# A DLRM tower on eight cores: 11 lookups and 15 gathered tables in place of 12 and 14, and weight loads at other points of the queue

**Profiler page.** The page is one execution under the profiler, slowest core; times in us unless marked ns, Lnnn a source line. Parts: engine busy times, 40 slices in busy tenths (PEclk is TensorE's granted clock), DMA queues, the critical chain, the costliest instruction groups (busy, mean ns, idle before and its releaser), DMA issues.

```text
span 75.1 us, 2023 instructions; the slowest of 8 cores (69.9 to 75.1 us)
## 1 busy us (share of the span) xinstructions
PE 63.0 (84%) x864; PEld 55.9 (74%) x864; DVE 37.2 (50%) x85; ACT 31.5 (42%) x53; POOL 33.1 (44%) x36
## 2 busy tenths in 40 slices
PE   5992999999989999964557997499749999999990
PEld 6890778999879999763536995488527888999750
DVE  4249996509999989920699600000380000760310
ACT  1689550757059399061349227300054003141411
POOL 5287888787547888878564875000000000000000
PEclk9999999999999999999655599999996599999999
DMA  0699999988958977992299621000000000000000
GB/s 5 180 222 275 301 262 302 314 335 183 244 125 168 312 175 220 312 386 98 41 254 345 225 59 61 9 0 9 9 0 0 0 9 0 9 4 0 0 9 1
DMA packets 4195, 10.25 MB, mean 137 GB/s; under 512 B 1165, under 2 KB 1818, under 8 KB 4186
## 3 DMA queue, kind: packets, MB, share of 16 engines
q1 hardware_dynamic: 3000, 8.01, 34.7%
q0 software_dynamic: 896, 1.84, 10.4%
q10 hardware_dynamic: 290, 0.27, 1.9%
HBM read 10.12 MB, written 0.00 MB: 135 GB/s over the span
## 4 chain that ended last, share of the span: by engine, by line
PE 80%; issue 8%; DVE 7%; ACT 2%
PE l_ps L352 14%; PE work_ps L352 13%; PE l_ps L364 10%; PE l_ps L418 10%; PE gram_ps L387 8%; PE work_ps L364 5%; PE l_ps L401 3%; DVE hot L570 3%; PE l_ps L446 3%; PE l_ps L373 3%; PE l_ps L431 3%; PE work_ps L431 3%; PE work_ps L373 2%; DVE turned L586 2%; PE work_ps L440 1%
## 5 line engine op out<-in xcount | busy, mean ns | idle before, releaser
L301 POOL DMA_INDIRECT rows<-table,gather_ids x28 | 32.1, 1148 | 12.2 <-issue 6.5
L570 DVE TENSOR_SCALAR hot<-lids 128x512 fp32r<-128x512 f32 x48 | 17.3, 429 | 8.2 <-PE l_ps L364 4.1
L576 DVE TENSOR_TENSOR table_hl<-table,table_hl 128x1024 fp32r<-128x1024 f32 (+1 forms) x11 | 12.3, 1152 | 1.6 <-issue 1.6
L472 ACT ACTIVATE table_hl<-table 128x1024 fp32r<-128x1024 f32 (+1 forms) x11 | 11.2, 1019 | 4.1 <-DMA table<-table 3.6
L476 ACT ACTIVATE emb<-l_ps 128x256 f32<-128x256 f32 x8 | 5.6, 696 | 12.5 <-remote 5.9
L352 PE MATMUL l_ps<-hot,table_hl 128*128 128x256 f32 x61 | 10.7, 325 | 0.0
L352 PEld LDWEIGHTS l_ps<-hot,table_hl 128*128 128x128 f32 x61 | 9.3, 221 | 0.9 <-issue 0.8
L364 PE MATMUL l_ps<-hot,table_hl 128*128 128x256 f32 x61 | 8.4, 283 | 1.7 <-issue 1.7
L364 PEld LDWEIGHTS l_ps<-hot,table_hl 128*128 128x128 f32 x61 | 7.8, 191 | 1.3 <-issue 1.3
L352 PE MATMUL work_ps<-hot,table 128*128 128x256 f32 x20 | 7.0, 519 | 1.6 <-DVE hot L570 1.6
L586 DVE STREAM_TRANSPOSE turned<-gram_ps 128x448 uint32<-128x448 uint32 (+1 forms) x4 | 2.4, 621 | 11.7 <-PE gram_ps L387 11.7
(11 more groups left out here) (56 smaller groups left out, 63.0 us busy)
## 6 DMA issues: line engine op xcount, KB each, us to landing
table<-table SPq DMA_DIRECT2D x11, 512.0 KB
w1p<-w_pairs SPq DMA_DIRECT2D x1, 768.0 KB
w1d<-w_dense SPq DMA_DIRECT2D x1, 512.0 KB
w_sb<-w SPq DMA_DIRECT2D x1, 512.0 KB
rows<-table,gather_ids POOLq DMA_INDIRECT x28, 2.5
table<-table ACTq DMA_DIRECT2D x1, 256.0 KB
table<-table SPq DMA_DIRECT2D x1, 256.0 KB
dense_sb<-dense_t SPq DMA_DIRECT2D x1, 128.0 KB
```

Source lines behind the costliest of these rows:

```text
L301: pool.indirect_dma_start(out=rows[:, t, g, :], out_offset=None, in_=tables[GATHERED[g]], in_offset=bass.IndirectOffsetOnAxis(ap=gather_id ...
L472: act.activation(table_hl[:, k % HALVES, 0, halved], table[:, k % TABLE_SLOTS, halved], ACT.Copy).then_inc(table_high, 1)
L570: dve.tensor_scalar(hot[:, s, c, 0:last - first, :], lids[:, first:last, :], float(c), None, ALU.is_equal) \
L576: dve.tensor_tensor(table_hl[:, k % HALVES, 1, halved], table[:, k % TABLE_SLOTS, halved], table_hl[:, k % HALVES, 0, halved].bitcast(fp32 ...
```

**Timings so far.**

| what | us |
|---|---|
| time, median of 3 (lowest to highest) | 76.27 (76.09 to 76.34) |
| profiled execution: its own time | 76.86 |
| its span, slowest core (core 5) | 75.1 |
| spans of cores 0 to 3 | 70.3, 71.7, 69.9, 73.6 |
| spans of cores 4 to 7 | 72.2, 75.1, 71.8, 74.5 |
| PE busy, core 5 | 63.0 (84%) |
| POOL busy, core 5 | 33.1 (44%) |
| DVE busy, core 5 | 37.2 (50%) |
| DMA moved, core 5 | 10.25 MB |

**Computes.**

```python
e = jnp.stack([tbl_0[ids[:, 0]], ..., tbl_25[ids[:, 25]]], axis=1)   # 26 tables of 128 columns, fp32
combined = jnp.concatenate([dense[:, None, :], e], axis=1)           # (2048, 27, 128)
inter = jnp.einsum('bfd,bgd->bfg', combined, combined)
z = jnp.concatenate([dense, inter[:, iu, ju]], axis=1)               # 351 pairs above the diagonal
h = jnp.concatenate([z, dense], axis=1)                              # (2048, 607)
h = jnp.maximum(h @ W_top1 + b_top1, 0.0)                            # 512
h = jnp.maximum(h @ W_top2 + b_top2, 0.0)                            # 256
y = h @ W_top3                                                       # 1
```

**Modification.** Table number 12 of the looked-up ones goes to the gathered ones: 11 lookups, 30 gathers. The groups of gathers are then 4, 4, 4, 3 for tile 0 and 4, 4, 4, 2, 1 for tile 1 (before: 4, 4, 4, 2 and 4, 4, 4, 1, 1). In TensorE's list only tile 1's group 0 stays ahead of the pairwise products of tile 0; group 1 goes behind them, to group 2. The load of `w1d` no longer waits for tile 0's last group; `small` and `w1p` wait for tile 1's group 1 in place of its group 0; `w2` waits for tile 1's last group. The rest lets the last set of ids and one-hots hold one lookup alone.

```diff
--- before.py
+++ after.py
@@ -12,7 +12,7 @@
 HIDDEN1, HIDDEN2 = 512, 256
 
 
-LOOKUPS = 12
+LOOKUPS = 11
 LOOKED_UP = [t for t in range(TABLES) if VOCAB[t] == 1000][:LOOKUPS]
 GATHERED = [t for t in range(TABLES) if t not in LOOKED_UP]
 CHUNKS = 8
@@ -78,7 +78,7 @@
     HALVES = 4
     TABLE_SLOTS = 6
 
-    PAIRS_OF_IDS = LOOKUPS // TOGETHER
+    PAIRS_OF_IDS = (LOOKUPS + 1) // TOGETHER
     IDS_BANK = [5, 4, 3, 2, 1, 0]
 
     TURNS = [(0, 14), (14, FEATURES)]
@@ -100,7 +100,7 @@
     LOOKED_FIRST = {j: (j - LEAD) // 2 + 1 for j in range(LEAD, TILES * G, 2)}
 
 
-    AFTER_LOOK = {3: ROWS[0][0:1], 5: ROWS[0][1:2], 7: ROWS[0][2:3], 9: ROWS[0][3:], 11: ROWS[1][0:2]}
+    AFTER_LOOK = {3: ROWS[0][0:1], 5: ROWS[0][1:2], 7: ROWS[0][2:3], 9: ROWS[0][3:], 10: ROWS[1][0:1]}
     PE_STEPS = []
     for first in range(0, LOOKUPS, TOGETHER):
         pair = range(first, min(first + TOGETHER, LOOKUPS))
@@ -114,7 +114,7 @@
 
     PE_STEPS += [("l1_dense", 1, 0)] + gram_parts(0, 0, 2) + [("l1_dense", 1, 1)] + gram_parts(0, 2, 4)
     PE_STEPS += [("l1_dense", 0, 0)] + gram_parts(0, 4, 6) + [("l1_dense", 0, 1)] + gram_parts(0, 6, 8)
-    PE_STEPS += ROWS[1][2:3] + [("z", 0, 0), ("z", 0, 1)] + ROWS[1][3:4] + [("z", 0, 2)] + ROWS[1][4:]
+    PE_STEPS += ROWS[1][1:3] + [("z", 0, 0), ("z", 0, 1)] + ROWS[1][3:4] + [("z", 0, 2)] + ROWS[1][4:]
 
     for part, (k, half) in enumerate([(k, half) for k in range(3) for half in range(2)]):
         PE_STEPS += [("l1", 0, k, half)] + gram_parts(1, part, part + 1)
@@ -275,11 +275,11 @@
             for k in range(5, LOOKUPS):
                 load_table(k)
 
-            wait_rows(0, len(GROUPS[0]) - 1)
             sp.dma_start(w1d[:, :, :], w1_dense).then_inc(w1d_in, 16)
-            wait_rows(1, 0)
+            wait_rows(1, 1)
             sp.dma_start(small_sb[:, :], small).then_inc(w1p_in, 16)
             sp.dma_start(w1p[:, :, :], w1_pairs).then_inc(w1p_in, 16)
+            wait_rows(1, len(GROUPS[1]) - 1)
             sp.dma_start(w2_sb[:, :, :], w2.rearrange("(c p) n -> p c n", p=128)).then_inc(w2_in, 16)
 
         @block.gpsimd
@@ -308,10 +308,11 @@
             def spread_ids(i):
 
                 bank = (work_ps + l1_ps)[IDS_BANK[i]]
-                for j in range(TOGETHER):
+                together = min(TOGETHER, LOOKUPS - TOGETHER * i)
+                for j in range(together):
                     k = TOGETHER * i + j
                     last = pe.matmul(bank[:, BATCH * j:BATCH * j + BATCH], bass.AP(pick, k, [[LOOKUPS, LOOKUPS], [0, 128]]),
-                                     ids_float[:, :], start=(j == 0), stop=(j == TOGETHER - 1))
+                                     ids_float[:, :], start=(j == 0), stop=(j == together - 1))
                 last.then_inc(ids_spread, 1)
 
             def wait_work_bank(*use):
@@ -459,8 +460,9 @@
             def relative_ids(i):
 
                 act.wait_ge(ids_spread, i + 1)
-                act.activation(lids[:, TOGETHER * i:TOGETHER * i + TOGETHER, :],
-                               (work_ps + l1_ps)[IDS_BANK[i]][:, :].rearrange("p (k s) -> p k s", s=BATCH),
+                together = min(TOGETHER, LOOKUPS - TOGETHER * i)
+                act.activation(lids[:, TOGETHER * i:TOGETHER * i + together, :],
+                               (work_ps + l1_ps)[IDS_BANK[i]][:, 0:BATCH * together].rearrange("p (k s) -> p k s", s=BATCH),
                                ACT.Identity, bias=minus_row[:, 0:1]).then_inc(lids_ready, 1)
 
             def high(k):
```

**Estimate beforehand.** The prediction took the gathers as the new bound: 7.3 us gained on core 7 and 6.2 on core 5, less 1 to 2 us for late landings and the clock, leaving 5.3. It forecast 71.0 us, between 68.8 and 74.8.

**After the run.** Slower: a run takes 1.9% more time than it did.

| | before | after |
|---|---|---|
| time, median of 4 runs each | 76.31 | 78.08 |
| ratio after / before | | 1.0192, 95% interval 1.012 to 1.0265 |
| profiled execution: its own time, its span | 76.86, 75.1 | 77.79, 76.0 |
| spans of cores 0 to 3 | 70.3, 71.7, 69.9, 73.6 | 68.8, 68.2, 66.6, 66.6 |
| spans of cores 4 to 7 | 72.2, 75.1, 71.8, 74.5 | 73.4, 75.9, 75.3, 76.0 |

The kernel became slower by 1.8 us as the medians go. Only the slowest core counts: in the profiled executions cores 0 to 3 gained 1.5 to 7.0 us, cores 4 to 7 lost 0.8 to 3.5.

A forecast was written before the change was run, and what follows sets the result against it.

The forecast's parts named there:

- TensorE's wait for tile 1's second group of rows: Core 7, after the last lookup: TensorE stands 5.14 us until tile 1's group 1 lands at 43.5; the change removes this.
- The lookups were forecast to end near 35.5: Core 7, TensorE: dropping one lookup saves about 2.4 us, so the lookups end near 35.5 instead of 37.92.
- the thirtieth gather would start at 45.2 and be there at 48.7: Core 7, end of GpSimd's row: last added gather starts at 45.2, ends at 46.1, lands 2.5 us later at 48.7.
- a start at 47.9: Core 5, last gather: 45.1 before plus two more gathers at 1.4 us each, with its rows landing at 50.4.
- tile 0's pairwise products near 43: Core 7, TensorE: products end near 43; with some 3 us for turning and copying, layer 1 could start at about 46.2.
- the gathers become the bound: Before layer 1: the last gathered rows set its start, about 49 on core 7; gains 7.3 us there, 6.2 on core 5.
- The way to a slower kernel that the forecast named: Last gathers start as late as core 5's and land in 8.08 us, giving 77.3 us; slower overall had chance 0.07.
- The forecast's last subtraction: Whole kernel: gains of 7.3 us on core 7 and 6.2 on core 5, less 1 to 2 us, said to leave 5.3.
- the 6.2 us of core 5: Core 5, start of layer 1: 56.9 before, about 50.7 after the change, a gain of 6.2 us.
- the 1 to 2 us that I gave back: Allowance of 1 to 2 us for gathers landing behind w1p and for a clock that falls in the wait.

**Why the prediction was wrong.**

The main cause: on the four cores of one die, TensorE gets through hardly any of tile 0's pairwise products (256 recorded matmuls) while GpSimd's gathers are in flight, so they are not done until after the last rows have landed. The change moved these products into that time, where they gained nothing, and put two more gathers at its end; on core 7 the last gather started at 45.25 in place of 42.79. With all the rest of the change kept and two gathers replaced by plain loads of as many rows (not the looked-up ones), the kernel took 75.96 us beside 76.78 for the kernel before; with them as gathers, 78.08 beside 76.31. The difference of the differences is 2.6 us, more than the loss of 1.8; the ratios to the kernel before are 0.9801 (0.9752 to 0.9849) and 1.0192 (1.012 to 1.0265). The two were measured on different chips, each beside its own kernel before.

Point by point:

- That TensorE's wait for tile 1's second group of rows (5.14 us on core 7) would go was right. The lookups were forecast to end near 35.5 there, 2.4 us earlier than before; they ended at 36.9, 1.0 earlier, and the products started at 37.99.
- That the thirtieth gather would start at 45.2 and be there at 48.7 on core 7 was right in its start (45.25). The load that waits for its rows was issued at 47.67, 2.4 us after that start: the 2.5 us from issue to landing already hold the gather's own 0.94 us, which the forecast had added to them. For core 5 a start at 47.9 was forecast and 45.6 measured.
- **The step that failed: "tile 0's pairwise products near 43".** They ended at 55.6 on core 7, and layer 1 started at 59.05 where 49 was forecast. Between 38.7 and 48.5 us TensorE got through 16 of their matmuls. I had taken them for work that needs TensorE alone. With eleven gathers replaced by plain loads the kernel took 69.27 us beside 76.78; there the products ran from 36.7 to 42.3 on core 5, and no core of the profiled execution was slower than 67.2 us. That is the forecast kernel, and on all eight cores it was seen only with these gathers gone.
- So "the gathers become the bound" was right with the wrong thing behind it. I let only the last group's transposes and layer 1 wait for the last landing. In fact more than eight tenths of the products (213 of 256 on core 7) came after it as well, and three of their four blocks then ran at the lower clock. On core 7 the products began in earnest at 49.0, where the forecast had layer 1 start.
- On cores 0 to 3 the forecast held: layer 1 started at 47.9 to 50.2 (forecast: about 49) and they ended at 66.6 to 68.8 us. The metric is the slowest core, and the slow four got slower.
- The way to a slower kernel that the forecast named, last rows that land 8 us late, gave 77.3 us, near the measured 78.08, but it is not what happened: on core 7 the last rows were there 2.4 us after their gather had started. The nearness is chance.
- The forecast's last subtraction does not come out: the 6.2 us of core 5, the slowest, less 1 to 2 leave 4.2 to 5.2, not 5.3. Beside the failed step this is small.
- Of the 1 to 2 us that I gave back for late landings and the clock, the clock was right in kind. Windows of the changed kernel's core 7, and of core 5 with eleven gathers replaced (busy us and count of each engine, then granted clock, DMA share, GB/s):

```profile
...
50.00:55.60 5.60, 5.60 (x205) 4.78 (x203) 0.00 (x0) 0.00 (x0) 0.00 (x0) 0.51 0.11 38
...
```

```profile
...
36.70:42.00 5.30, 4.53 (x254) 3.95 (x257) 0.00 (x0) 0.42 (x1) 0.00 (x0) 1.00 0.42 131
...
```

After ten nearly idle microseconds TensorE stood at 0.51 of its clock, the level of 1.2 GHz, and did 205 matmuls in 5.6 us; where it had been busy before, it stood at 2.4 GHz and did 254 in 5.3. The Trainium skill (TensorE: Matmul & The Clock Gate, Part 1) tells of the same two levels; the trace agrees, 0.51 against 1.00. The kernel before paid this as well, behind its own wait: its core 7 stood at 0.69 from 47 to 57 us, the changed kernel's at 0.58.

The trace of before had shown the slow stretch twice, and I read past it. On core 5, the slowest, TensorE did its lookups one to four matmuls at a time with holes between them that nothing explains:

```profile
...
34.03 0.63 PE L364 MATMUL l_ps<-hot,table_hl 128*128 128x256 f32 x4 [0.86 <-issue]
...
35.52 0.28 PE L364 MATMUL l_ps<-hot,table_hl 128*128 128x256 f32 x1 [0.85 <-issue]
...
37.01 0.81 PE L364 MATMUL work_ps<-hot,table_hl 128*128 128x256 f32 x3 [0.86 <-issue]
...
```

And on core 7, ScalarE copied the twelfth lookup, which was done at 37.92, only at 43.93:

```profile
...
40.96 0.68 ACT L476 ACTIVATE emb<-l_ps 128x256 f32<-128x256 f32 x1 [3.49 <-remote]
...
43.93 0.68 ACT L476 ACTIVATE emb<-l_ps 128x256 f32<-128x256 f32 x1 [2.29 <-remote]
...
```

The wait for rows that I counted as 5 us to be won was lying over this. Had it been taken away alone, the products would probably have met late copies or the slow stretch. With 12 lookups and 28 gathers, and the order and loads as changed, one core's TensorE did wait 4.6 us for such a copy and the three others of its die had the slow stretch, and the time was 76.93 us (76.04 to 80.32) beside 76.94: nothing won that the spread would show.

The parts, each undone by itself: two gathers fewer gave 2.6 us; 12 lookups and 28 gathers again brought the kernel level with the one before; the weight loads as before gave 78.29 beside 76.94, 1.35 above instead of 1.8, too little to tell; the group of rows back ahead of the products gave 79.96 beside 76.94, so that part of the change did not cause the loss. With the products held until all rows had landed, the kernel took 78.74 beside 76.94, 1.8 above like the changed one: starting them early gave the slow cores nothing.

What stays open: what holds TensorE back in the stretch. That its instructions come slowly is my reading of idle time marked "issue" and of copies marked "remote"; no row shows a late instruction. That the stretch goes with the gathers is shown three ways: it is gone with eleven gathers replaced, it ends 2.6 to 3.7 us earlier with two fewer (45.3 and 46.45 beside 49.02), and it does not come when the products start behind the last landing. Its end lies between 1.2 us before and 1.4 us after the issue of the load that waits for the last rows. But gathers in flight are not all it takes: most lookups ran undisturbed beside gathers, and on core 5 of the kernel before the holes ended at 40.05 although gathers went on to 46. Whether GpSimd's writing of descriptors or the transfers do it was not tried, nor why one die has it and the other not.

**What to carry to other kernels.**

A wait that a trace shows can lie over a second limit; before counting it as a gain, look at what the other engines and cores did in that stretch, above all for idle time marked "issue" or "remote" with evenly spaced single instructions. In these runs work made of many short matmuls was badly placed beside indirect gathers on one die's cores; where a trace shows this, count such a stage from the last landing, and count each gather moved in front of it in full. When the metric is the slowest core, work the sum out for each die: here one die gained 1.5 to 7.0 us and the other lost 0.8 to 3.5.

**What the hardware showed that was not expected.**

- With gathers in flight, TensorE of one die's cores went on at one to five matmuls at a time, mostly 0.7 or 1.4 us apart (16 in ten microseconds on core 7); core 2, on the other die, did blocks of 64 in 0.75 us beside its own gathers. With the change in, the slow cores were 4 to 7 on one chip and, with two gathers replaced, 0 to 3 on the other.
- ScalarE can be late beside the gathers too: on core 7 of the kernel before two copies started 4 and 6 us after their lookups were done, and with the weight loads as before TensorE of core 4 waited 7.55 us for one. That this has the same cause as the slow stretch is likely, not shown.
- A second, smaller hole lies at a fixed place in TensorE's list, after 228 of tile 0's 256 matmuls, on the other die's cores: 2.7 us on core 0 and 1.3 on core 2 of the changed kernel, with `w1p` just issued. With the weight loads as before it was 5.15 us on core 2. The instruction queue moved 7 packets, 0.11 MB, in the whole run, and one of them moved on core 2 between 38 and 42 us. The Trainium skill (Runtime: NRT & Kernel Launch, Instruction fetch mechanics) says that an engine's instructions are refilled in 16 KiB blocks through a DMA queue of the sequencer's own, mostly hidden; 7 packets for 0.11 MB agree with the size. Whether the hole is the wait for such a block is not shown, but they go together: the packet began to move near 40.0 on core 0, 38.8 on core 2 and, in the hole of 5.15 us, 43.8, and the products went on at 44.07, 41.12 and 46.26.
- In the slow stretch of core 7, from 36 to 50 us, the trace has no packet of the instruction queue at all (the gathers' queue has 313). So that stretch is not a wait for the transfer of such a block.
